# A new order for VectorE in the heads of a retention layer, and a rebuilt tail of that layer

**Profile.** The page is one execution under the profiler, slowest core; times in us unless marked ns, Lnnn a source line. Parts: engine busy times, 40 slices in busy tenths (PEclk is TensorE's granted clock), DMA queues, the critical chain, the costliest instruction groups (busy, mean ns, idle before and its releaser), DMA issues. The chain is left out here.

```text
span 1972.8 us, 27473 instructions
## 1 busy us (share of the span) xinstructions
PE 1857.7 (94%) x10157; PEld 1453.4 (74%) x10157; DVE 1132.6 (57%) x1940; ACT 475.8 (24%) x623; POOL 972.2 (49%) x1147
## 2 busy tenths in 40 slices
PE   6999999999999999999999679998899999988999
PEld 5788888888888888888888558886664444456887
DVE  6674674773856747747737543313667888625601
ACT  4211211211211112112112020002414666643200
POOL 5676655755746646557535245544721221234432
PEclk9999999999999999999999879999976999989999
DMA  2111111111111111111101112201033333011112
GB/s 98 46 55 51 44 40 45 43 49 39 43 40 45 48 40 43 35 45 48 48 14 53 43 45 81 84 24 50 22 65 54 53 58 57 8 33 44 49 48 70
DMA packets 50502, 93.57 MB, mean 47 GB/s; under 512 B 8753, under 2 KB 13489, under 8 KB 50033
## 3 DMA queue, kind: packets, MB, share of 16 engines
q1 hardware_dynamic: 49776, 91.13, 16.9%
q10 hardware_dynamic: 640, 1.31, 0.4%
HBM read 76.15 MB, written 2.10 MB: 40 GB/s over the span
## 5 line engine op out<-in xcount | busy, mean ns | idle before, releaser
L366 POOL TENSOR_TENSOR a_w_l<-a_raw,a_w_h 128x1024 fp32r<-128x1024 f32 x96 | 217.8, 2269 | 8.0
L696 DVE TENSOR_TENSOR x<-x,a_ps 128x1024 f32<-128x1024 f32 x64 | 77.3, 1217 | 183.9 <-PE a_ps L165 183.9
L1546 ACT ACTIVATE a_pr<-a_ps 128x1024 f32<-128x1024 f32 (+1 forms) x192 | 153.2, 811 | 88.4 <-PE a_ps L1753 71.5
L1496 POOL TENSOR_SCALAR_AFFINE_SELECT a_pr<-a_pr 128x256 f32<-128x256 f32 x128 | 52.0, 406 | 215.0 <-ACT a_pr L1546 213.3
L1773 PE MATMUL a_ps<-a_K,a_Q 64*128 64x512 f32 (+2 forms) x384 | 137.0, 455 | 11.2 <-DVE a_mx L1652 8.8
L165 PE MATMUL a_ps<-a_tt_h,a_w_l 128*128 128x512 f32 x376 | 147.0, 391 | 0.0
L163 PE MATMUL a_ps<-a_tt_h,a_w_h 128*128 128x512 f32 x376 | 146.5, 390 | 0.0
L164 PE MATMUL a_ps<-a_tt_l,a_w_h 128*128 128x512 f32 x376 | 146.4, 389 | 0.0
L72 POOL TENSOR_TENSOR tick<-neg_half 128x1 f32<-128x1 f32 x120 | 26.4, 220 | 231.6 <-PE a_ps L165 223.0
L1648 DVE CUSTOM_DVE_ANT_0 a_masked<-a_ps,a_mask 128x384 bf16<-128x384 f32 (+3 forms) x256 | 115.1, 486 | 34.1 <-PE a_ps L1773 32.7
L163 PE MATMUL a_ps<-xh_h,a_w_h 128*128 128x512 f32 x290 | 120.0, 414 | 12.1 <-DVE a_th L648 8.4
(11 more groups left out here) (246 smaller groups left out, 4786.4 us busy)
## 6 DMA issues: line engine op xcount, KB each, us to landing
a_raw<-in_a_wpair SPq DMA_DIRECT2D x96, 256.0 KB, 2.6
f_raw<-in_f_w SPq DMA_DIRECT2D x33, 320.0 KB, 2.9
a_raw_s<-in_a_wout SPq DMA_DIRECT2D x32, 256.0 KB, 2.9
f_raw<-in_f_w SPq DMA_DIRECT2D x32, 256.0 KB, 2.6
a_raw_s<-in_a_wv SPq DMA_DIRECT2D x28, 256.0 KB, 2.6
a_cst<-in_a_cst SPq DMA_DIRECT2D x32, 129.0 KB
a_Q<-a_q_h SPq DMA_DIRECT2D x64, 64.0 KB
a_K<-a_k_h SPq DMA_DIRECT2D x54, 64.0 KB
```

Of the source, the lines that this page charges most:

```text
L366: nc.gpsimd.tensor_tensor(to_l, src, to_h, ALU.subtract).then_inc(s(done), 1)
L696: nc.vector.tensor_tensor(a, a, UNIT[i % 2], ALU.add).then_inc(s("out_added"), 1)
L1496: nc.gpsimd.affine_select(tri, tri, [[0, 2], [1, P]], ALU.is_ge, 0.0, base=0, channel_multiplier=-1).then_inc(s("selected"), 1)
L1546: nc.scalar.activation(pr[n % SLOTS][:, 2 * i:2 * i + 2, 0:width], S[at % 2][:, :, skip:skip + width], ACT.Exp, scale=0.25).then_inc(s("sc ...
```

**Starting point.**

- median of three runs: 1972.66 us
- the profiled execution's own time: 1974.55 us
- its span: 1972.8 us
- PE busy: 1857.7 us (94%)
- DVE busy: 1132.6 us (57%)
- POOL busy: 972.2 us (49%)
- ACT busy: 475.8 us (24%)
- PE busy from 60 to 1084 us (the heads): 1003.68 of 1024.00 us, granted clock 1.00
- PE busy from 1084 to 1150 us (the tail): 41.70 of 66.00 us, granted clock 0.77
- DVE's add of one output unit (L696): 1217 ns
- POOL's subtraction over 128x1024 (L366): 2269 ns

**Computes.**

```python
x = x + retention(layernorm(x))      # 32 heads of 128, D = 512, 1024 positions: the change is here
x = x + ffn0(layernorm(x))           # SwiGLU with low-rank parts, 1376 wide
x = x + attention1(layernorm(x))     # 32 heads of 16, causal, ALiBi
x = x + ffn1(layernorm(x))           # GELU, 2048 wide

def retention(h):
    q, k, v = silu(h @ qkv_w.T)                    # by head
    for each block:                                # a running state per head
        out = (q k^T * decay) v + (q * q_decay) state
        state = state * block_decay + (k * k_decay)^T v
    a = out * rsqrt(mean(out ** 2 over all heads) + eps) * norm_w
    return (sigmoid(h @ gate_w.T) * a) @ out_w.T
```

**Modification.** In the heads, `sums` is cut in two: the state recurrence now runs between its halves. The high part of the gated head is made ahead of the gate projection's sums, the low part stays between them and `last_sums`. In the fourth step the first of the four output adds comes ahead of the decay of q and of the running sum of squares.

`plain`, which projects one head's gates without Strassen's scheme, runs over the contraction outside and over the two halves of the positions inside, and POOL may start on the next weights once the first half of the contraction is done.

In the tail, PE multiplies the 31st head's half of the last output for six of the eight tiles before it has the 32nd head (four ahead of its attention, two behind), each tile in a bank of its own; the squares of the last head are added by POOL instead of DVE; the product with `ones` stands ahead of the 32nd head's half; and each pair of tiles is added to `acc`, then to the residual, as soon as its unit is done. The transposes of the next norm move to banks 6, 7, 2 and 3.

```diff
...
         b = dict(top, bank=lambda t: LNB[TO.index(t)], xn=th[1][:, :].rearrange("p (a b) -> p a b", a=2))
-        b2 = dict(top, bank=lambda t: ps[:, t, :], xn=th[1][:, :].rearrange("p (a b) -> p a b", a=2))
+        b2 = dict(top, bank=lambda t: ps[:, (6, 7, 2, 3)[t], :], xn=th[1][:, :].rearrange("p (a b) -> p a b", a=2))
         heads_of = lambda ap: ap.rearrange("p (c q) -> p c q", c=NC)
...
                 if plain_ahead:
-                    pool.wait_ge(s("plain_done"), 2)
+                    pool.wait_ge(s("plain_began"), 2)
                 elif not (isinstance(p, int) and p == 0):
...
                 both(w_h[:, 0:A12], w_l[:, 0:A12], raw[:, 0:A12], "wx_ready", "wx_hi", p)
-                if not plain_ahead and not (isinstance(p, int) and p == 0):
+                if plain_ahead:
+                    pool.wait_ge(s("plain_done"), 2)
+                elif not (isinstance(p, int) and p == 0):
                     pool.wait_ge(s("p4"), p)
...
                 f0_split_w(nc, pool, s2, top, w, 0)
+            pool.wait_ge(s("squared"), H0)
+            pool.wait_ge(s("sq_added"), H0 - 1)
+            nc.gpsimd.tensor_tensor(sq_sum[:, :], sq_sum[:, :], sq, ALU.add).then_inc(s("sq_added"), 1)
             pool.wait_ge(s("ms_ready"), 1)
...
-            def sums(p, n, u1, to22, sq_free):
+            def sums(p, u1, sq_free):
...
                 nc.vector.tensor_tensor(U3, C21, U2, ALU.add).then_inc(s("u3"), 1)
+            def more_sums(p, n, to22):
                 dve.wait_ge(s("u3"), p + 1)
...
                                                op0=ALU.add, op1=ALU.mult).then_inc(s("gated"), 1)
+            def add_square(n):
+                dve.wait_ge(s("squared"), n)
                 if not (isinstance(n, int) and n == 1):
...
-            def gate_parts(n, jp, pairs):
+            def gate_high(n, jp, pairs):
...
                 nc.vector.tensor_scalar(g_h[:, jp % 2, :], TH[jp][:, :], nwcol, None, ALU.mult).then_inc(s("g_hi"), 1)
+            def gate_low(n, jp):
+                nwcol = nw_half[:, n - 1:n] if isinstance(n, int) else nw_half[:, bass.ds(n - 1, 1)]
                 dve.wait_ge(s("g_hi"), n)
...
-            def add_out(pair):
-                if not (isinstance(pair, int) and pair == 0):
+            def add_out(pair, i, units=(UNIT[0], UNIT[1], UNIT[0], UNIT[1])):
+                if i == 0 and not (isinstance(pair, int) and pair == 0):
                     dve.wait_ge(s("out_added"), 4 * pair)
-                for i in range(4):
-                    dve.wait_ge(s("out_done"), 4 * pair + i + 1)
-                    a = acc[:, 2 * i:2 * i + 2, :].rearrange("p a b -> p (a b)")
-                    nc.vector.tensor_tensor(a, a, UNIT[i % 2], ALU.add).then_inc(s("out_added"), 1)
+                dve.wait_ge(s("out_done"), 4 * pair + i + 1)
+                a = acc[:, 2 * i:2 * i + 2, :].rearrange("p a b -> p (a b)")
+                nc.vector.tensor_tensor(a, a, units[i], ALU.add).then_inc(s("out_added"), 1)
             def decay(n, g, j):
...
                 start = first and j == 0
-                sums(p, n, U1_QK, kT[:, X2], n - 1)
+                sums(p, U1_QK, n - 1)
                 if not start:
                     states(n, jp)
+                more_sums(p, n, kT[:, X2])
                 last_sums(p, n, U1_QK, qT[:, X1], qT[:, X2], kT[:, X1])
...
                     gate(n, jp, 2 * g + (1, 1, 2, 2)[j])
+                if j == 3:
+                    add_out(2 * g, 0)
+                if not start:
+                    add_square(n)
+                if not start and j < 3:
+                    gate_high(n, jp, 2 * g)
                 if j == 1 or (j == 2 and not last):
...
                     one, two = (TH[1], TH[2]) if j == 1 else (TH[3], TH[0])
-                    sums(pg, n, U1_G, two[:, X2], n)
+                    sums(pg, U1_G, n)
+                    more_sums(pg, n, two[:, X2])
                 if not start and j < 3:
-                    gate_parts(n, jp, 2 * g)
+                    gate_low(n, jp)
                 if j == 1 or (j == 2 and not last):
...
                 if j == 3:
-                    add_out(2 * g)
-                    gate_parts(n, jp, 2 * g + 1)
+                    for i in (1, 2, 3):
+                        add_out(2 * g, i)
+                    gate_high(n, jp, 2 * g + 1)
+                    gate_low(n, jp)
                 if j == 0 and not first:
-                    add_out(2 * g - 1)
+                    for i in range(4):
+                        add_out(2 * g - 1, i)
                 dve.wait_ge(s("keys_turned"), n + 1)
...
             gate(H0, G4 - 1, 2 * NG + 1)
-            gate_parts(H0, G4 - 1, None)
-            add_out(2 * NG - 1)
+            gate_high(H0, G4 - 1, None)
+            gate_low(H0, G4 - 1)
             dve.wait_ge(s("sq_summed"), 1)
...
                                     ).then_inc(s("ms_ready"), 1)
-            dve.wait_ge(s("rms_ready"), 1)
-            dve.wait_ge(s("out_added"), 8 * NG)
-            dve.wait_ge(s("x_again_in"), 16)
             def x_out(t):
+                if t % 2 == 0:
+                    add_out(2 * NG - 1, t // 2, (UNIT[0], UNIT[1], TU, UNIT[0]))
+                    dve.wait_ge(s("out_added"), 8 * NG - 3 + t // 2)
+                if t == 0:
+                    dve.wait_ge(s("rms_ready"), 1)
+                    dve.wait_ge(s("x_again_in"), 16)
                 nc.vector.scalar_tensor_tensor(out=x[:, t, :], in0=acc[:, t, :], scalar=rms[:, t:t + 1],
...
-            def plain(a_h, a_l, at, done):
-                for half, out in enumerate((C11, C12)):
-                    q = slice(half * BANK, (half + 1) * BANK)
-                    for k in range(KT):
-                        w = slice(at[k], at[k] + P)
+            def plain(a_h, a_l, at):
+                for k in range(KT):
+                    for half, out in enumerate((C11, C12)):
+                        q, w = slice(half * BANK, (half + 1) * BANK), slice(at[k], at[k] + P)
                         last = mm3(nc, out, a_h[:, w], a_l[:, w], xh_h[:, k, q], xh_l[:, k, q], k == 0, k == KT - 1)
+                    if k == 1:
+                        last.then_inc(s("plain_began"), 1)
                 last.then_inc(s("plain_done"), 1)
...
             def project_v(t, bank, parts=range(KT)):
...
                         pe.wait_ge(*wait)
-                    plain(w_h, w_l, [A11, A11 + P, A12, A12 + P], 2)
+                    plain(w_h, w_l, [A11, A11 + P, A12, A12 + P])
                 if j == 3:
...
             pe.wait_ge(s("v_first"), 7)
-            plain(o_h[:, 0, :], o_l[:, 0, :], [0, P, 2 * P, 3 * P], 1)
+            plain(o_h[:, 0, :], o_l[:, 0, :], [0, P, 2 * P, 3 * P])
             pe.wait_ge(s("t_lo"), 4)
...
                 step(NG - 1, j, False, True)
+            def last_out(t, h):
+                q = slice(t * P, (t + 1) * P)
+                return mm3(nc, ps[:, t % 6, :], g_h[:, h, q], g_l[:, h, q], o_h[:, h, :], o_l[:, h, :], h == 0, h == 1)
             update(H0, G4 - 1)
+            pe.wait_ge(s("g_ready"), H0 - 1)
+            pe.wait_ge(s("o_ready"), H0 - 1)
+            for t in range(4):
+                if t % 2 == 0:
+                    pe.wait_ge(*after_out(8 * NG - 4)[t // 2])
+                last_out(t, 0)
             attend(H0, G4 - 1)
-            output_pair(2 * NG - 1, after_out(8 * NG - 4))
+            for t in (4, 5):
+                last_out(t, 0)
             pe.wait_ge(s("sq_added"), H0)
...
             last.then_inc(s("sq_summed"), 1)
+            pe.wait_ge(s("g_ready"), H0)
+            pe.wait_ge(s("o_ready"), H0)
+            for t in range(NT):
+                if t >= 6:
+                    pe.wait_ge(s("out_added"), 8 * NG - 3)
+                    last_out(t, 0)
+                last = last_out(t, 1)
+                if t % 2:
+                    last.then_inc(s("out_done"), 1)
             ln_tensor(nc, pe, s2, b2, F0_EARLY, F0_EARLY)
...
```

**Outcome.** The kernel now needs 1.8% less time.

The kernel took 1939.51 us, the median of four runs (1937.06 to 1939.70), against 1973.82 us (1971.14 to 1975.54) for four runs of the kernel before: a ratio of 0.9817, interval 0.9801 to 0.9834, or 33 to 39 us less. The profiled execution's own time was 1937.06 us, its span 1935.3 us.

What follows compares the result with a forecast made beforehand. The prediction took TensorE to set the pace in the heads, and the tail to be a chain of engines without overlap. 16 us from the heads and 10 us from the tail, together 26 us, gave 1946.5 us, range 1939 to 1956.

Steps and rivals of the forecast that it cites:

- the heads' term: Heads: three causes of TensorE waiting make up 18.8 us, of which the prediction took 16 us as gained.
- 15 waits for the gate sums: Heads: with the high part moved ahead, the sums' first add ends some 2 us sooner; all 8.4 us should go.
- 8 waits for output adds: Heads: the first output add no longer stands behind sum of squares and decay; most of 7.4 us should go.
- GpSimd's earlier start on the last weights: Heads: GpSimd starting sooner on the last weights should return about 2.5 of 3.0 us.
- The state recurrence: Heads: in its new place it meets no wait of PE; no gain was counted for it.
- The feared cost: Heads: GpSimd doubles the high part's 2.54 us; PE waits 2.5 us in 15 places, 37 us, about 1984; slower 0.03.
- The tail: After the heads: end gains about 10.5 us, three output adds moving between residuals; 10 us taken, allowing for low clock.
- the first residual: Tail: with squares summed beside the gate's split and less output ahead, it starts at about 1118, 14 us sooner.

**Why the gain was larger than predicted.**

**The direction and the places were right.** The prediction was 1946.5 us, 26 us less: 16 us in the heads from three groups of waits of PE, 10 us in the tail. The medians came out 34.3 us apart (1973.82 and 1939.51 us). Between the two profiles the heads got 20.65 us shorter and the tail 11.17 us. The main cause of the measured gain is VectorE's new order in the heads, which took away the waits of PE for VectorE's sums and output adds: nearly all of the 20.65 us falls at the 22 places in the heads where these waits had stood. With that order undone and the new tail kept, the kernel took 1963.47 us, 0.9961 of the kernel before, against 0.9817 with all of the change.

**The step that failed is the size of the heads' term: the listed idle time was taken as the price of a stall.** The profile's list of waits showed 8.4 us in 15 waits for the gate sums and 7.4 us in 8 waits for output adds. The prediction let all of the first and most of the second go, added 2.5 us for GpSimd's earlier start on the last weights, and took 16 us for the three. By the shift of PE's products at each stall, the 15 waits were worth about 11.7 us, the seven waits for output adds that lie in the heads about 8.9 us, and GpSimd's earlier start less than 0.1 us. So two prices were too low and one too high, and the high one hid part of the miss. The low ones have one reason. In a running stream of products a new one starts before the row of the last one ends: rows last 0.39 us and start about 0.23 us apart. A stall costs the difference of starts. Behind the scores it was 2.57 us with a stall and 1.70 us without, so 0.87 us, though the list showed 0.62. With the gated head's high part alone put back, 12 stalls cost 10.45 us, 0.87 each; with the first output add alone put back, six cost 6.14 us, 1.02 each, against 0.80 listed. With both and the state recurrence put back the same 4200 products took 16.64 us more, the sum of the two. Over the whole of the heads the list of the kernel before has 15.5 us in these 22 waits (the eighth wait for an output add, 0.25 us, lies in the tail), and the heads gained 20.65 us: 0.23 us more for each wait. The Trainium skill ("TensorE: Matmul & The Clock Gate", section "Step-by-step: what each phase is for") says that the drain of one product overlaps the fill of the next, and the trace agrees, with 0.23 us between starts under rows of 0.39 us. The Trainium skill ("Perfetto Trace Analysis", section "Tensor Engine Instruction (MATMUL, LD_WEIGHTS)") adds that the profiler's end of a product is estimated, not observed; the starts, which the reckoning above goes by, do not depend on it.

**One term of the heads was too large.** GpSimd's earlier start on the last weights was to return about 2.5 of 3.0 us; the wait is still 2.9 us. GpSimd could not use the early signal, because it was still adding up these weights when it came. In the kernel after:

```profile
1038.06 1.60 POOL L379 TENSOR_TENSOR a_raw<-a_raw 128x256 f32<-128x256 f32 x1
1039.73 1.06 POOL L382 TENSOR_TENSOR a_raw<-a_raw 128x256 f32<-128x256 f32 x1
1040.88 1.90 POOL L66 TENSOR_SCALAR a_w_h<-a_raw 128x1024 fp32r<-128x1024 f32 x1
```

The split (L66) starts 0.09 us after the last of the adds, as it had in the kernel before, and by then PE was past the product that gives the signal (`plain`): the transposes behind it had started at 1040.39.

**The state recurrence gave nothing, as said.** With it alone put back, 4200 products of the heads took 776.46 us against 776.45.

**The feared cost did not come.** The strongest way to a longer time was that GpSimd's work stretches the high part, now ahead of the gate sums, to twice its 2.54 us, and that PE then waits for the sums in each of 15 places. The high part took 1.22 or 1.23 us in all 15 steps with gates, less than the 2.2 to 2.5 us of its old place; it was the low part that got longer (2.7 to 3.4 us, where it had taken 1.7 to 1.9). In a second step of a group the bank came free 0.33 us before PE's next product needed it. That margin is all that remains there.

**The tail was foreseen nearly right:** 10 us, measured 11.17 between the two profiles, and 8.1 to 9.9 us between the kernel with the old tail and new heads (61.82 us) and the profiles with the new tail (51.96 to 53.68 us). As foreseen, the first residual no longer stands behind the whole output: it starts 14.7 us sooner, where 14 was estimated. The three output adds between residuals take back 3.5 us (12.09 to 15.60). A part that the prediction did not price is the 31st head's half of the products in PE's idle time. With these made together with the 32nd's, the tail took 57.52 us, 3.8 to 5.6 us more than in the other profiles with the new tail, so they carry some 4 to 5 us of the gain: the idle before the attention came back (2.77 us), the granted clock over the product with `ones` was 0.50 instead of 0.84, and twelve products instead of six stood ahead of the first output add. The two other parts of the tail, the squares summed first and the residual by parts, were not taken apart.

**Behind the tail lie 6.3 us that the prediction had no term for, and they are not shown to belong to the change.** The profile after was faster by 3.9 us in the opening of the second layer and by 2.4 us in the third, with no instruction changed. The third layer took 446.8 to 455.8 us over the eight profiles of this case, so its 2.4 us say nothing. The opening took 19.3 to 19.8 us in four profiles and 23.1 to 23.6 us in four others. Two of the long ones had the new tail ahead and two the old; none of the short ones had the old. Its granted clock was 0.97 to 0.99 in the short openings and 0.78 or 0.79 in the long ones. The old tail may make the long opening likelier; two profiles of it are too few to say. What sets the clock there stays open.

**What to carry to other kernels.**

Price a stall of a pipelined TensorE by the distance between two starts with and without it, not by the idle time in the list: here 22 stalls, listed at 0.2 to 2.3 us, cost about a quarter of a microsecond each more than listed, a third more in all. When two traces have the same products in the same order, lay the n-th on the n-th; the shift shows each stall, what it was worth, and also what changed where nothing was edited. Before a signal is moved forward, look whether the engine that waits for it would have been free.

**What was not expected of the hardware.**

A part of the program that nothing had touched took either about 19.5 or about 23.4 us in the eight profiles, at a granted clock of 0.97 to 0.99 or of 0.78 to 0.79. In all four long ones, and in none of the short ones, the clock was half over the 14 products that follow three short idle times of PE, though these idle times are the same in all eight. In the heads, too, stretches of 3.4 us at half clock appeared in some profiles and not in others. A gain of 4 us read from one pair of profiles can be that.

VectorE's split of one head over 128x1024 had no fixed duration: the high part took 0.75 us in the tail of the kernel before (at 1112.80, with GpSimd idle) and up to 2.54 us in its heads, the low part 1.28 and, in the kernel after, up to 3.42 us. Where the low part took 3.40 us, it began 0.06 us behind this subtraction of GpSimd and ended 1.07 us behind its end:

```profile
619.14 2.39 POOL L366 TENSOR_TENSOR a_w_l<-a_raw,a_w_h 128x1024 fp32r<-128x1024 f32 x1
```

The Trainium skill ("SBUF — State Buffer", section "Who interferes with whom") says that the two engines share a pair of SBUF ports: an instruction of VectorE with two inputs in SBUF, as the low part is, reads through it, and in VectorE's 2-port modes, which `tensor_scalar` (the high part) can enter, whoever issues first holds the pair for the whole instruction. These durations agree with it, and no run here tested it by itself.
